# Value matmuls of attention issued for two groups in succession, at every second group

### Which function is being tuned?

```python
qkv = x @ W_attn.T + b_attn
q, k, v = heads(split(qkv))            # (4, 16, 1024, 8)
q, k = q * f, k * f                    # position factors
att = softmax(where(causal, q @ k.T / sqrt(8), min))
x = layernorm(x + (att @ v) @ W_proj.T + b_proj)
logits = x @ Wr + br                   # 8 experts, the top two kept
gate = softmax(logits of the top two)
y = sum over the two of gate * (relu(x @ W1[e] + b1[e]) @ W2[e] + b2[e])
x = layernorm(x + y)
```

### Which lines change?

At even groups TensorE issues no value matmuls. At odd groups it issues those of the groups three and two before, one right after the other, at the same place within the group. The other engines' instructions and all waits stay as they are.

```diff
                     if fill:
                         fill_max(*fill)
-                    if k == min(VALUES_AFTER, FILLS[g] - 1):
-                        if g >= LAG:
-                            values(u, q, g - LAG)
-                        elif not (isinstance(b, int) and b == 0 and q == 0):
-                            values(u - 1, (q - 1) % 4, NG - LAG + g)
+                    if g % 2 == 1 and k == min(VALUES_AFTER, FILLS[g] - 1):
+                        for late in (g - LAG - 1, g - LAG):
+                            if late >= 0:
+                                values(u, q, late)
+                            elif not (isinstance(b, int) and b == 0 and q == 0):
+                                values(u - 1, (q - 1) % 4, NG + late)
```

### What does the profiler show before the change?

One profiled execution on the slowest core, in us unless ns is written; L12 is line 12 of the kernel. 1 busy time (PEld: TensorE's weight loads), 2 busy tenths in 40 slices (PEclk: granted clock), 3 DMA queues, 4 the chain that ended last, 5 costly groups with the idle time before them and its releaser, 6 DMA issues. The chain is left out here.

```text
span 840.7 us, 17076 instructions
## 1 busy us (share of the span) xinstructions
PE 688.4 (82%) x4590; PEld 356.2 (42%) x4590; DVE 556.8 (66%) x1968; ACT 456.4 (54%) x915; POOL 323.5 (38%) x436
## 2 busy tenths in 40 slices
PE   3299899969999999799999999998720999999900
PEld 1113233324443334343333444332320999999900
DVE  5298789848999999699998899990260122222246
ACT  4404566636666676465675665678500555555505
POOL 6002134311224563212654422156243255555556
PEclk9556999969999999899999999999955899999965
DMA  2533702550430353312045152000123987777464
GB/s 78 67 37 55 110 4 33 67 70 8 72 114 1 53 119 49 81 39 78 8 102 91 33 89 66 3 17 31 44 87 108 308 255 229 219 229 226 137 171 129
DMA packets 68680, 78.07 MB, mean 93 GB/s; under 512 B 9181, under 2 KB 50655, under 8 KB 68592
## 3 DMA queue, kind: packets, MB, share of 16 engines
q1 hardware_dynamic: 59824, 66.46, 34.6%
q0 software_dynamic: 4544, 8.47, 3.2%
q10 hardware_dynamic: 4224, 2.10, 1.0%
HBM read 43.88 MB, written 14.76 MB: 70 GB/s over the span
## 5 line engine op out<-in xcount | busy, mean ns | idle before, releaser
L629 ACT ACTIVATE pt<-ring_exp 128x512 f32<-128x512 f32 (+1 forms) x608 | 316.8, 578 | 220.6 <-PE ring_exp L1014 216.6
L999 PE MATMUL ring_max<-k_st,q_st 96*128 96x512 bf16 (+3 forms) x768 | 240.6, 350 | 36.7 <-DMA k_st<-parts 15.0
L722 DVE CUSTOM_DVE_ANT_0 ring_max<-ring_max,causal 128x384 f32<-128x384 f32 (+3 forms) x512 | 236.5, 521 | 29.9 <-PE ring_max L999 27.2
L1014 PE MATMUL ring_exp<-q_st,k_st 99*128 99x512 bf16 (+3 forms) x768 | 227.7, 335 | 18.6 <-DMA q_st<-shift_t 14.5
L727 DVE TENSOR_REDUCE neg<-ring_max 128x1 f32<-128x512 f32 x256 | 162.7, 684 | 33.0 <-PE ring_max L999 29.1
L1030 PE MATMUL o_bank<-pt,v_aug 128*32 128x512 f32 (+3 forms) x1536 | 166.3, 506 | 2.0 <-POOL pt L519 1.0
L519 POOL TENSOR_SCALAR_AFFINE_SELECT pt<-pt 128x512 f32<-128x512 f32 x128 | 81.2, 636 | 203.8 <-ACT pt L629 202.0
L1014 PEld LDWEIGHTS ring_exp<-q_st,k_st 99*128 99x128 bf16 x768 | 71.9, 99 | 157.2 <-ACT pt L629 95.4
L999 PEld LDWEIGHTS ring_max<-k_st,q_st 96*128 96x128 bf16 x768 | 72.4, 100 | 128.9 <-DVE neg L722 56.9
L1268 POOL DMA_INDIRECT y_dram<-y_gated,dest_i x78 | 76.7, 983 | 81.5 <-DVE y_gated L1350 69.6
L1345 DVE TENSOR_TENSOR y_sum<-yp,w 128x256 f32<-128x256 f32 x39 | 16.6, 425 | 113.2 <-PE yp L1418 113.2
(11 more groups left out here) (132 smaller groups left out, 496.0 us busy)
## 6 DMA issues: line engine op xcount, KB each, us to landing
w<-in_w_all SPq DMA_DIRECT2D x39, 578.0 KB, 4.4
q_st<-parts SPq DMA_DIRECT2D x144, 64.0 KB
k_st<-parts SPq DMA_DIRECT2D x144, 64.0 KB
xin<-rows_dram SPq DMA_DIRECT2D x39, 130.0 KB, 2.4
rows<-x_dram SPq DMA_DIRECT2D x16, 256.0 KB, 3.0
x_t<-in_xT SPq DMA_DIRECT2D x4, 512.0 KB, 5.6
x_res<-in_x SPq DMA_DIRECT2D x4, 512.0 KB, 3.6
x_dram<-x SPq DMA_DIRECT2D x8, 256.0 KB, 2.3
```

Of the source, the lines that this page charges most:

```text
L629: act.activation(pt[:, slot, k * per_bank:(k + 1) * per_bank, 0:w], ring_exp[(FILL0[g] + k) % RING_EXP][:, 0:per_bank * w].rearrange("p (h ...
L722: last = dve.tensor_tensor_reduce(out=tile, in0=tile, in1=causal[:, BANK - w:], op0=ALU.add, op1=ALU.min, scale=-1.0, scalar=-MASKED, accu ...
L999: last = pe.matmul(ring_max[n % RING_MAX][:, h * w:(h + 1) * w], q_st[q][0:SHIFT_ROW, h0 + h, P * i:P * (i + 1)], k_st[q][0:SHIFT_ROW, h0 ...
L1014: last = pe.matmul(ring_exp[s % RING_EXP][:, h * w:(h + 1) * w], k_st[q][0:SHIFT_ROW + PARTS, k * per_bank + h, P * j:P * (j + 1)], q_st[q ...
```

### How fast was the old version?

| | us |
|---|---|
| median of three runs | 841.37 |
| the profiled execution, its own time | 842.53 |
| its span | 840.7 |
| TensorE matmul busy | 688.4 |
| VectorE busy | 556.8 |
| ScalarE busy | 456.4 |
| GpSimd busy | 323.5 |

### What was expected?

The prediction took VectorE to pace attention nearly everywhere. Added idle at the wide pairs, less small waits that go, made a net 0.6 us per unit over 16 units, +9 us, so 850 us, range 840 to 863.

### Faster or slower?

Change in run time: +2.6%.

The kernel with the change took 861.88 us (median of 4 runs, 858.84 to 863.94); the kernel before, on the same chip, 840.82 us (4 runs, 835.87 to 842.99). The ratio is 1.0256, with a 95% interval of 1.020 to 1.031: 21 us slower.

A forecast was written before the change was run, and what follows sets the result against it.

The forecast's parts named there:

- The direction and the mechanism: Attention bursts: slower (chance 0.70); VectorE's three maximum fills, 1.9 us, just cover one group of 512, not two, needing 2.9.
- The idle per burst: Pairs issued in groups 7 and 9: VectorE should sit idle 0.7 to 1.1 us.
- The other pairs: Groups 11 and 3: little added, VectorE already waited 0.63 us there; pairs of 256 and 128 columns are covered.
- The gaps saved at each change from fills to value matmuls: TensorE saves 0.1 to 0.25 us per pair, about 1 us per unit, but seldom sets the pace.
- The main rival of the prediction: TensorE paces groups 6 to 9, 0.71 us per fill against VectorE's 0.63: gain 0.4 us per unit, 835 us; faster 0.14.
- ScalarE whose waiting costs the time: Attention: the prediction said ScalarE already waits 161.2 us for its fills and its wait only moves.
- the last term of the sum: Whole attention: idle added at wide pairs, less small waits gone at single groups, net 0.6 us per unit, 16 units: +9 us.

### Why was the prediction right, and what it sized too low?

**The direction and the mechanism held, for half of the loss.** Attention works in 16 units (one sequence and one quad, that is four heads), each of 12 groups, and a burst is the value matmuls issued in one piece. The prediction said that VectorE, with at most three banks of maxima in hand (1.9 us of work), covers a burst of one group of 512 columns (1.00 us) and not one of two. That is the main cause of the 21 us. With only the two pairs of wide groups made, and all other value matmuls single, the kernel took 863.8 us, as slow as the whole change at 861.9, against 841.8 before; with only the other four pairs made it took 833.6. With the same wide groups issued as late in the mean, but singly, it took 849.3, so 10 to 14 us come from joining them (10 by the profiled executions, 14 by the medians). In the trace of the change VectorE finishes what it has in hand at 304.72 us, the burst ends at 304.81, and VectorE starts again at 305.57 after 0.84 us of idle. In 13 of the 16 units, which lost 10.2 us together, VectorE's idle grew by 11.8. The other 10 us lie in three units, and there the prediction had not the whole mechanism.

**The idle per burst.** Forecast were 0.7 to 1.1 us of idle after the two wide pairs, those issued in groups 7 and 9. The typical values (medians over units) are 0.84 and 1.17 us. The second is larger than the first since two of the three fills in hand have 384 columns, not 512, and last 0.52 us instead of 0.65. The two gaps grew by 0.85 and 0.97 us per unit and an ordinary unit by only 0.78, since other waits shrank; the prediction had netted this to 0.6 without giving the terms.

**The other pairs.** Forecast was that the narrow pairs, and those that had only one fill between them before, add little. VectorE's idle ahead of its fills with these pairs alone is 3.41 us per unit against 3.38, and the kernel became 1.0% faster (0.1% to 2.0%). Not quite covered were the pairs of 256 and 128 columns, which the prediction called covered: with the change the idle after them rose by 0.29 and 0.18 us per unit. The gaps saved at each change from fills to value matmuls were real, 2.00 us for two single wide bursts against 1.86 for a pair; that they make the 1.0% was not shown.

**The pacing engine.** The main rival of the prediction, TensorE as the engine that sets the pace in groups 6 to 9 and so a gain of 6 us, fell: the pairs in these groups saved TensorE the same gaps and made the kernel slower. That it is ScalarE whose waiting costs the time, which had grown by 21.6 us, fell too for the change as a whole: with four banks for the maxima and two for the exponentials, where ScalarE should starve sooner, the change cost nothing that can be measured (852.9 against 855.8 us without it).

**The step that was off is the last term of the sum**, a net 0.6 us per unit for all 16 units, +9 us. The loss was 21 us, in the upper part of the range and more than twice the +9. In 13 of the 16 units it is 0.78 us each, 10.2 us in all: near the estimate. In the fifth and the thirteenth unit it is 2.7 and 4.7 us. In the thirteenth VectorE has other work and makes TensorE wait (1.45 us in one gap), and the clock falls from 2.4 to 1.2 GHz just as a burst begins, so that the burst takes 3.5 us and VectorE idles 2.69. The prediction had priced all bursts at full clock. In the last unit the loss is 2.7 us. That unit has no maximum fills at all, so there it is not VectorE that waits for its fills but ScalarE (busy 19.7 of 24 us there before): the clock falls, a burst of two wide groups takes 3.1 us, and ScalarE idles 2.68 us after it. That 861.9 us still fell within the forecast range of 840 to 863 is in part luck: the mechanism foretold makes 10 of the 21 us, and the other 10 come from units in which something else is added.

The Trainium skill, "TensorE: Matmul & The Clock Gate", section "A second HAM failure mode: psum-queue depth-cycling", tells of a kernel in which frequent short idles between groups of matmuls, as TensorE passes through its PSUM banks, made the clock swing between its two levels. The trace agrees that it takes no long wait, for the gap before the fall at 514 us was 1.45 us; whether frequency of such gaps matters here it does not show.

What the runs show of these three units is that their loss follows the time at half clock more than the length of a burst. Time at half clock in the unit (rounded) and what the unit lost against before, in us:

| | fifth | thirteenth | last | the other 13 |
|---|---|---|---|---|
| the change | 3, +2.7 | 7, +4.7 | 3, +2.7 | +10.2 |
| only the wide pairs | 3, +2.5 | 7, +4.9 | 3, +3.0 | +9.8 |
| the wide groups late but single | 3, +3.0 | 7, +4.2 | 3, +2.2 | -0.1 |
| only the other pairs | 3, +1.0 | 0, -0.1 | 0, -0.2 | -3.6 |
| the change, single bursts in the first quad | 0, -0.7 | 3, +0.6 | 3, +2.8 | +6.2 |

**What stays open.** How much of the loss the clock makes was not isolated. The value matmuls of the wide groups issued singly but a few fills later (849.3 us) lose 9.4 us in the same three units and nothing in the others taken together, so a loss of that size there does not need the long bursts. With the change undone in the first quad of each sequence (4 of the 16 units) the kernel took 848.0 us, and most of the stretches stood elsewhere. So up to 10 us of the 21 (7.4 in two units, 2.7 in the last) come with a fallen clock, and small changes of order move the place where it falls; why it falls where it does is not known. The clock was seen together with the losses, and not switched on and off by itself, and a stretch at half clock went once with a loss of 0.6 us and once with 1.0.

### What carries over to other kernels?

When one engine feeds others through rings of buffers, the longest stretch in which it does something else has to be shorter than what the ring holds of the slowest consumer's work: here 3 x 0.63 us against a burst of 1.0 us (covered but for 0.07 and 0.33 us) or 1.86 us (not covered), with 1.1 us around it for the last fill before and the first after. Batching the feeder's other work saves 0.14 us a time (1.86 us for 2.00, 0.79 for 0.93) and can pay only where the batch still fits, nearly so with the narrow pairs; so batch by duration, not by count. And look at the granted clock unit by unit: in three units of this kernel it fell after the change, and the same burst then lasted nearly twice as long (3.51 us against 1.86).

### What did the runs show of the hardware?

The granted clock fell from 2.4 to 1.2 GHz in the middle of dense work, after TensorE had been busy 7.55 of 9 us with one gap of 1.45 us. At the same place before the change it had been busy 8.65 of 9 us and did not fall. Neither number tells by itself when it falls: before the change TensorE was then busy 4.71 of 6 us, with a gap of 1.05 us at 509.5, and kept its full clock; with single bursts in the first quad a gap of the same length at 511.5 us came 1.8 us before a fall.

The value matmuls of a group, each on 32 columns of the array, overlap: 8 of 512 columns in fp32, 616 ns each in the mean, keep the fills away for 1.00 us, 16 for 1.86 us, and at half clock 8 take 1.87 us and 16 take 3.51 us.
